# A fused graph block on one core: logits matmuls at other slots of the step, and row maximum, shift and base computed on DVE instead of ACT

## What was changed

The three logits matmuls that a step makes for the pair after next or the one behind it move from slots 8, 13 and 15 to slots 6, 10 and 13. The fourth stays at slot 1. The maximum of a row over its two halves, negated (`nmax`), was made on ACT with three small instructions ahead of each tile's exponential; it is now one DVE instruction behind the second `take_in` (`top_of`). Two further small values, `shift` and `base`, made on ACT behind the exponential, are made by two DVE instructions in `origin`, behind `nearest`. Two new semaphores carry them to ACT. On POOL, `moments` of a coming pair moves ahead of `scale` and of the second tile's `second_parts`.

```diff
--- before.py
+++ after.py
@@ -106,8 +106,6 @@
         msq = sb("msq", [P, 2])
         var = sb("var", [P, 4])
         mx = sb("mx", [P, 4, 2])
-        nmx0 = sb("nmx0", [P, 4])
-        rise = sb("rise", [P, 4])
         nmax = sb("nmax", [P, 4])
         shift = sb("shift", [P, 4])
         base = sb("base", [P, 4])
@@ -206,6 +204,8 @@
         ks_ready = sem("ks_ready")
         lg_full = sem("lg_full")
         lg_copied = sem("lg_copied")
+        nmax_ready = sem("nmax_ready")
+        base_ready = sem("base_ready")
         ex_done = sem("ex_done")
         q2_ready = sem("q2_ready")
         st_read = sem("st_read")
@@ -656,12 +656,12 @@
                         second_parts(there[0])
                     density(n, there[1])
                     shortfall(n, there[1])
+                    if g >= 0 and g + 2 < NP:
+                        moments(G + 2)
                     if n and g >= 2:
                         scale(g - 2, spread_1, scale_1)
                     if n:
                         second_parts(there[1])
-                    if g >= 0 and g + 2 < NP:
-                        moments(G + 2)
                 if n == 0:
                     pool.wait_ge(tp_full, ring["turn", last_in_xf, 7] + 1)
                     pl.memset(xf_nat[:, :, D:D1], 1.0).then_inc(xf_ones, 1)
@@ -740,24 +740,16 @@
             def exps(T):
                 k = T % 4
                 one = slice(k, k + 1)
-                act.wait_ge(lg_copied, 2 * T + 2)
-                sc.activation(nmx0[:, one], mx[:, k, 0:1], ACT.Identity, scale=-1.0)
-                sc.activation(rise[:, one], mx[:, k, 0:1], ACT.Relu, bias=mx[:, k, 1:2], scale=-1.0)
-                sc.drain()
-                sc.activation(nmax[:, one], rise[:, one], ACT.Identity, bias=nmx0[:, one], scale=-1.0)
-                sc.drain()
+                act.wait_ge(nmax_ready, T + 1)
                 sc.activation(exps_of(T), exps_of(T), ACT.Exp, bias=nmax[:, one], scale=1.0,
                               accum_out=zrow[:, one]).then_inc(ex_done, 1)
-                act.wait_ge(poly_ready, T // 2 + 1)
-                sc.activation(shift[:, one], nmax[:, one], ACT.Identity, bias=nmean[:, one], scale=-1.0)
-                sc.drain()
-                sc.activation(base[:, one], shift[:, one], ACT.Identity, bias=poly[:, k, 0:1], scale=-1.0)
 
             def guess(n, T):
                 k = T % 4
                 one, part = slice(k, k + 1), poly[:, k, :]
                 act.wait_ge(ex_done, T + 1)
                 sc.activation(lnz[:, one], zrow[:, one], ACT.Ln, scale=1.0 / N)
+                act.wait_ge(base_ready, T + 1)
                 sc.drain()
                 sc.activation(ell[:, one], lnz[:, one], ACT.Identity, bias=shift[:, one], scale=1.0
                               ).then_inc(ell_ready, 1)
@@ -1088,6 +1080,20 @@
                                 ps_lg[:], 1.0, None, ALU.mult, ALU.max, accum_out=mx[:, k, half:half + 1]
                                 ).then_inc(lg_copied, 1)
 
+            def top_of(T):
+                k = T % 4
+                v.drain()
+                v.tensor_scalar(nmax[:, k:k + 1], mx[:, k, 0:1], mx[:, k, 1:2], -1.0, ALU.max, ALU.mult
+                                ).then_inc(nmax_ready, 1)
+
+            def origin(T):
+                k = T % 4
+                dve.wait_ge(poly_ready, T // 2 + 1)
+                v.tensor_tensor(shift[:, k:k + 1], nmean[:, k:k + 1], nmax[:, k:k + 1], ALU.subtract)
+                v.drain()
+                v.tensor_tensor(base[:, k:k + 1], poly[:, k, 0:1], shift[:, k:k + 1], ALU.subtract
+                                ).then_inc(base_ready, 1)
+
             def squares(G):
                 dve.wait_ge(tp_out, ring["form", G, 0] + 1)
                 for j in range(2):
@@ -1335,9 +1341,13 @@
                 first = [tile_no(n, 0, j) for j in range(2)]
                 take_in(first[0], 0)
                 take_in(first[0], 1)
+                top_of(first[0])
                 squares(NP * n)
                 take_in(first[1], 0)
                 take_in(first[1], 1)
+                top_of(first[1])
+                for T in first:
+                    origin(T)
                 squares(NP * n + 1)
                 for g in range(NP + 2 + n):
                     G = NP * n + g
@@ -1351,7 +1361,10 @@
                         under(here[0])
                         if new:
                             take_in(there[0], 1)
+                            top_of(there[0])
                         nearest(here[0])
+                        if new:
+                            origin(there[0])
                         if n and g >= 3:
                             norm_2(g - 3)
                         if new:
@@ -1359,6 +1372,7 @@
                         under(here[1])
                         if new:
                             take_in(there[1], 1)
+                            top_of(there[1])
                     if g >= NP and n:
                         norm_2(g - 3)
                         rectify(g - 3)
@@ -1372,6 +1386,8 @@
                             norm_1(g - 2)
                         continue
                     nearest(here[1])
+                    if new:
+                        origin(there[1])
                     if n and g >= 3:
                         rectify(g - 3)
                     border_value(G)
@@ -1665,11 +1681,11 @@
                 logits(n, 1, 1, 0)
                 for g in range(NP + 2 + n):
                     for s in range(16):
-                        if g + 2 < NP and s == 8:
+                        if g + 2 < NP and s == 6:
                             logits(n, g + 2, 0, 0)
+                        if g + 2 < NP and s == 10:
+                            logits(n, g + 2, 0, 1)
                         if g + 2 < NP and s == 13:
-                            logits(n, g + 2, 0, 1)
-                        if g + 2 < NP and s == 15:
                             logits(n, g + 2, 1, 0)
                         if chunk(n, g, s + 2):
                             turns(*chunk(n, g, s + 2))
```

## What the kernel has to compute

```python
def _top_p_attention(X, W1, W2, W3):
    q = X @ W1.T @ W2.T
    k = X @ W3.T
    probs = softmax(q @ k.T)                      # 4096 x 4096
    idx = argsort(-probs); sp = take_along_axis(probs, idx)
    keep_sorted = cumsum(sp) - sp < 0.9           # smallest set of entries that holds 0.9
    A = probs * mask
    return A / A.sum(-1, keepdims=True)

R = (S + I) / rowsum;  Xf = Xa = X
for n in range(2):
    A = _top_p_attention(Xa, W1, W2, W3)
    Xf = R @ Xf
    Xa = A @ Xa
    Z = Z + Xf @ U1[n].T + Xa @ U2[n].T
x = x + layernorm(X + Z) * ln_g + ln_b
h = relu(layernorm(x)); Wh = h @ W
e = leaky_relu(e_src[:, None] + e_dst[None, :]); masked softmax over the edges
out = x + alpha @ Wh
```

## The kernel as it stood

| | |
|---|---|
| median of 3 runs | 2550.34 us (2546.19 to 2557.63) |
| profiled execution | 2553.14 us, span 2551.3 us |
| busy share of the span | PE 80%, DVE 80%, ACT 73%, POOL 30% |
| chain that ended last | PE 33%, DVE 23%, ACT 18%, issue 11%, DVE's queue 9% |
| PE idle before the logits matmuls (L1506) | 195.4 us, 188.9 us of it released by DVE's `take_in` (L1087) |
| PE idle before the transposes (L1550) | 114.4 us, 114.1 us of it released by ACT's `turn_out` (L854) |
| DVE idle before `take_in` (L1087) | 122.5 us, 118.3 us of it released by the logits (L1506) |
| DVE idle before `under` (L1165) | 68.5 us, 60.4 us of it released by ACT's `border2` (L845) |

### Profiler output for the unedited kernel

How to read it: one execution, slowest core, us unless ns; L and a number is a source line. 1 busy time by engine, 2 the same in 40 slices (tenths; PEclk the granted TensorE clock), 3 DMA queues, 4 the chain that set the end, 5 groups by cost and what they waited for, 6 DMA issues and landing times.

```text
span 2551.3 us, 44283 instructions
## 1 busy us (share of the span) xinstructions
PE 2041.6 (80%) x15407; PEld 1788.0 (70%) x15407; DVE 2050.3 (80%) x3882; ACT 1852.5 (73%) x2915; POOL 772.4 (30%) x1545
## 2 busy tenths in 40 slices
PE   6389999999899993487887786868488882899898
PEld 3168877888787891276776676767377881888888
DVE  4798888888888803988798888888988744999996
ACT  3978888788877637999877797878389621666665
POOL 3243233232433202433444343423244301111110
PEclk9689999999999996699988898989799895999999
DMA  3012222222222341022333332332133336455451
GB/s 95 4 53 91 95 93 90 83 95 92 86 91 89 101 134 27 4 87 75 74 58 77 73 82 59 68 86 62 35 79 83 104 79 202 178 196 186 176 198 57
DMA packets 77104, 235.89 MB, mean 92 GB/s; under 512 B 11424, under 2 KB 56352, under 8 KB 56352
## 3 DMA queue, kind: packets, MB, share of 16 engines
q1 hardware_dynamic: 76080, 232.50, 30.5%
q10 hardware_dynamic: 752, 0.16, 0.0%
HBM read 220.30 MB, written 12.34 MB: 91 GB/s over the span
## 4 chain that ended last, share of the span: by engine, by line
PE 33%; DVE 23%; ACT 18%; issue 11%; DVEq 9%; ACTq 3%; DMA 2%; SPq 0%; POOL 0%; POOLq 0%
PE ps_lg L1506 5%; PE ps_tp L1550 4%; PE ps_r L1560 4%; PE ps_r L1575 4%; PE ps_a L1575 4%; ACT unread L782 4%; PE ps_a L1560 4%; ACT e_ring L749 3%; DVE cand L1172 3%; DVEq L1418 3%; DVE e_ring L1408 3%; DVE w_buf L1165 3%; DVE e_ring L1087 3%; DVEq L1234 2%; PE ps_r L1710 2%
## 5 line engine op out<-in xcount | busy, mean ns | idle before, releaser
L854 ACT COPY at_ring<-ps_tp 128x512 f32<-128x512 f32 x512 | 288.8, 579 | 296.2 <-PE ps_tp L1550 291.7
L1506 PE MATMUL ps_lg<-k_t,q_cur 64*128 64x512 f32 x1024 | 291.5, 693 | 195.4 <-DVE e_ring L1087 188.9
L782 ACT ACTIVATE unread<-e_ring,minus,rate 128x4096 uint8<-128x4096 f32 x108 | 410.6, 3802 | 4.6
L1550 PE MATMUL ps_tp<-ident,e_ring 128*128 128x128 f32 x1728 | 280.8, 288 | 114.4 <-ACT at_ring L854 114.1
L1087 DVE TENSOR_SCALAR_CACHE_REDUCE e_ring<-ps_lg 128x2048 f32<-128x2048 f32 x108 | 247.5, 2292 | 122.5 <-PE ps_lg L1506 118.3
L1172 DVE MAX8 cand<-w_buf 128x8 f32<-128x256 f32 x1024 | 340.1, 411 | 0.1
L1550 PEld LDWEIGHTS ps_tp<-ident,e_ring 128*128 128x128 f32 x1728 | 207.4, 147 | 184.3 <-ACT at_ring L854 137.3
L573 POOL TENSOR_SCALAR tgt<-zrow 128x1 f32<-128x1 f32 x64 | 128.5, 2008 | 609.4 <-ACT e_ring L749 487.2
L1506 PEld LDWEIGHTS ps_lg<-k_t,q_cur 64*128 64x128 f32 x1024 | 98.4, 206 | 299.0 <-DVE e_ring L1087 194.4
L1165 DVE SCALAR_TENSOR_TENSOR w_buf<-e_ring,hi 128x4096 f32<-128x4096 f32 x54 | 242.2, 4485 | 68.5 <-ACT hi L845 60.4
L1291 DVE SCALAR_TENSOR_TENSOR e_ring<-e_ring,vst 128x4096 f32<-128x4096 f32 x43 | 191.3, 4482 | 20.7 <-issue 20.7
(11 more groups left out here) (363 smaller groups left out, 4897.1 us busy)
## 6 DMA issues: line engine op xcount, KB each, us to landing
adj_ring<-in_adjt SPq DMA_DIRECT2D x128, 1024.0 KB, 5.1
e_ring<-in_adj SPq DMA_DIRECT2D x16, 2048.0 KB, 7.9
adj_ring<-in_adj SPq DMA_DIRECT2D x16, 2048.0 KB, 7.6
q_cur<-q_scratch SPq DMA_DIRECT2D x64, 64.0 KB, 2.5
e_ring<-in_x SPq DMA_DIRECT2D x4, 512.0 KB, 6.8
z_scratch<-z_out SPq DMA_DIRECT2D x16, 128.0 KB, 1.8
k_t<-z_scratch SPq DMA_DIRECT2D x16, 128.0 KB, 2.1
k_t<-in_x SPq DMA_DIRECT2D x16, 128.0 KB, 2.3
```

The source lines that it names most:

```text
L782: sc.activation(unread[:], exps_of(T), (ACT.Relu, ACT.Sign)[kind], bias=minus1[:], scale=rate[:, k:k + 1], accum_out=sums[:, k, kind:kind ...
L854: sc.copy(at_ring[:, i % 4, :], ps_tp[:, use % 2, :]).then_inc(tp_out, 1)
L1506: mm = t_.matmul(ps_lg[:, u, 512 * c:512 * c + 512], q_cur[rows, g % 2, P * j:P * j + P], k_t[rows, col:col + 512], start=True, stop=True)
L1550: mm = t_.transpose(bank[:, P * i:P * i + P], exps_of(T)[:, P * blk:P * blk + P], ident[:])
```

## On the chip

Slower: a run takes 2.6% more time than it did.

The changed kernel takes 2618.72 us (median of 4, 2612.59 to 2622.62) against 2550.69 us before: 1.026 times as long, 95% interval 1.023 to 1.0294, so about 68 us slower.

The account below looks back on a forecast made before the run. The first pass was taken as a loop of PE and ACT, the second as paced by DVE in most steps. Plus about 15 us, and plus 24 less some 19 us, summed to plus 20 us: 2570 us, range 2515 to 2605.

Parts of the forecast that it names:

- the coupling at slot 10: PE at slot 10 must now wait for the next step's first take_in, ending at 541.8, when PE arrives already.
- The work moved from ACT to DVE: ACT's small rounds around each exponential go, 1.7 us of a tile's chain; DVE gets 1.2 us more a step.
- The first-pass loop: PE from slot 10 to slot 1's logits, then DVE's list: 53 us, losing 1 us a step, about 15 us.
- The second pass: Late DVE holds up PE's slots 10 to 12: 1.5 us on 16 steps, 24 us, less some 19 us from ACT.
- The case for the other side: Coupling seldom last, no DVE wait for slot 13's logits, ACT's shorter chain in every step: 2505 us; faster 0.3.

## Afterwards

### Why the prediction had the direction right and the size wrong

**Main cause.** A step handles one pair of tiles, and PE goes through 16 slots in it. The logits call that moves from slot 13 to slot 10 makes PE wait, three slots earlier, for DVE's first `take_in` of the next step, and PE's list is in order, so everything behind it waits too. That call alone, moved in the kernel before, takes 2642.0 us against 2549.4 us, plus 92.6 us. The rest of the change is a gain: with the logits where they were, the new DVE instructions and POOL's order give 2530.55 us, minus 19 us.

The two parts add up to 72 to 74 us, near the 68 us measured, but that is luck, since they do not add up in either pass. With the three calls moved and nothing else, the first pass is 14.9 us longer and the second 71.3 us; with the DVE and POOL part alone they are 13.8 and 12.3 us shorter. Together they are 29.6 and 32.2 us longer. In the first pass the gain is lost and more, in the second it is worth three times as much.

The prediction said 2570 us, 2515 to 2605; the kernel took 2618.72. It named the coupling at slot 10, but put both passes too low: plus 15 us for the first and plus 5 us for the second, where 29.6 and 32.2 us were measured.

**The work moved from ACT to DVE: right for DVE, too high for ACT in the second pass.** The prediction priced it at 1.2 us of DVE a step, and as a gain of 1.7 us of chain a tile on ACT. Three steps of the second pass that follow each other and end in the long `settle`, in which DVE hardly waits, went from 69.8 to 70.9 us with this part alone, so 1.1 us. On ACT the gain shows where ACT bounds: the first pass fell from 52.5 to 51.4 us a step. The prediction gave this gain away in the first pass, where it was indeed lost, and counted 19 us in the second, where this part alone gained 12.3 us.

**The first-pass loop: right in kind, half in size.** The prediction closed a loop of PE's work from slot 10 to the logits of slot 1 and DVE's list behind them, 53 us a step, and so 15 us for the pass. Measured: 54.5 us and 29.6 us. DVE's part is as forecast: from `take_in` at 532.41 to the logits at 561.88 it is 29.5 us. PE's part is 25.0 us, from 507.41 to 532.41, where the prediction had 23.4 us. The step that failed here is that PE's work keeps its price when a wait is put ahead of it. PE's timeline, the changed kernel and then the kernel before with only the logits moved:

```profile
561.88 3.54 PE L1522 MATMUL ps_lg<-k_t,q_cur 64*128 64x512 f32 x8 [3.98 <-DVE e_ring L1079]
```

```profile
556.16 1.99 PE L1506 MATMUL ps_lg<-k_t,q_cur 64*128 64x512 f32 x8 [2.66 <-DVE e_ring L1087]
```

and the granted clock in the changed kernel, columns as before (stretch, length, PE busy, clock, DMA share, GB/s):

```profile
557.90:561.80 3.90, 0.01 (x1) 1.00 0.00 0
561.90:565.40 3.50, 3.50 (x9) 0.54 0.08 19
565.50:600.00 34.50, 33.60 (x272) 1.00 0.29 98
```

PE stands idle for 4 us and then makes the logits at a clock of 0.54, mostly its lower level of 1.2 GHz. Between 200 and 800 us there are 11 such waits, 3.9 to 4.3 us long, and behind all of them the logits took 3.1 to 3.7 us. With the logits moved but the maxima still on ACT, PE came later and waited 2.7 to 3.2 us; there the logits took 1.99 us in four cases of 11 and 2.4 to 3.8 us in the others. The four steps with 1.99 us took 52.1 to 52.2 us, the others 53.8 to 54.7 us: at full clock the loop is as short as a step of the kernel before (52.5 us in the mean), so what the first pass loses against that kernel is lost with the clock. So ACT's shorter chain did not shorten the step: PE arrived sooner, waited longer, and paid with its clock. The Trainium skill has this of TensorE ("TensorE: Matmul & The Clock Gate", "HAM oscillation — how this bites in real kernels"): where PE waits long between bursts it is throttled and the next burst starts slow. The trace agrees, 0.54 against 1.00.

**The second pass: the step that failed most.** The prediction put 1.5 us on each of 16 steps for the held-up slots and took 19 us back, plus 5 us in all. Measured: plus 32.2 us. The six steps of this pass that end in `settle` (settle steps) grew by 42.0 us together, 5.2 to 9.0 us each, and the other nine shrank by 9.8 us. The prediction knew that PE could not do slots 10 to 12 meanwhile, but asked only what this does to ACT, put too low a price on it, and averaged over unlike steps.

Two things follow from those slots. First, ACT waits for PE's transposes of slot 10, 19.2 us in the middle one of the three settle steps that follow each other. So its `hi` comes late, and DVE waits for it and then for the logits of slot 1:

```profile
1431.86 4.48 DVE L1171 SCALAR_TENSOR_TENSOR w_buf<-e_ring,hi 128x4096 f32<-128x4096 f32 x1 [2.50 <-ACT hi L837]
...
1439.24 2.29 DVE L1079 TENSOR_SCALAR_CACHE_REDUCE e_ring<-ps_lg 128x2048 f32<-128x2048 f32 x1 [2.88 <-PE ps_lg L1522]
```

In these three steps the two waits are 2.8 and 5.2, 2.5 and 2.9, 1.6 and 4.2 us; in the kernel before DVE waited for neither there. With the 1.1 us of new DVE work they make 9.0, 6.5 and 6.9 us, of the 9.0, 6.5 and 7.4 us by which the steps grew.

Second, the products of slot 11 free the buffer of the given matrix, and what PE makes at the slot's end lets SyncE's list go on; the next load leaves after them. The chain of waits of that step in the changed kernel:

```profile
1411.01 3.78 PE ps_lg L1522 x8
...
1420.99 0.33 SPq L387
...
1421.36 0.43 SPq L389
...
1421.84 12.90 DMA adj_ring<-in_adjt
...
1434.78 1.16 PE ps_a L1591 x8
...
1437.27 1.94 PE ps_lg L1522 x8
...
1439.24 2.29 DVE e_ring L1079
```

From PE's release at 1411.01 the way to the logits of slot 1, and so to DVE, is a DMA, for which PE waits 1.4 us here and 25.9 us in the whole kernel. Two runs show that this matters: with the first matrix load put ahead of the stores in SyncE's list, and the logits left at slot 10, PE did not wait for it at all and the kernel took 2588.48 us, 30 us less, with 28 us of it in the second pass (1020.4 to 992.8). The settle steps gave back 15.5 us of their 42.0 us; the three above still took 74.7 to 75.1 us, with DVE waits of 2.4 to 2.6 us for `hi` and 1.25 us for the logits. So the load is the smaller part of what they lost, and PE's and ACT's held-up work the larger. With the logits at slot 12, behind slot 11's work, the three settle steps fell to 71 us, without either wait, and the kernel took 2547.57 us. At slot 11, still ahead of that work, it took 2619.62 us, as at slot 10.

**The case for the other side** was a coupling that seldom comes last, with ACT's gain in every step, 2505 us. In the first pass of the changed kernel DVE stood 5.1 to 5.2 us in front of the logits of slot 1 in each of steps 2 to 14, so the coupling came last each time. What ACT's gain is worth without the coupling was measured with the logits left in place, 2530.55 us.

**What stays open.** With the call at slot 11 the first pass has steps as long as at slot 10, through another loop (PE and ACT, with a chunk at half clock after an idle of 2.85 us). That no logits are left at slot 8 to shorten that idle time fits the traces (2.15 us and mostly full clock with the calls where they were), but no run moved that call back by itself. With the call at slot 12 the kernel is still 17 us slower than with all calls where they were, 27.1 us more in the first pass and 13.0 us less in the second; the share of the calls at slots 6 and 13 in this was not measured. Nor did a run put back POOL's order alone.

### What to carry to other kernels

A wait moved forward in an engine's list moves everything behind it: write down what those slots release on the other engines, DMA queues included, since the slot that frees a load's buffer, lets a store go or feeds a waiting engine can be worth more than its own 2 us. Price a new wait with the clock that follows it, since PE can give back a saved microsecond as idle time, and then more in slow matmuls. And work out long and short steps apart: an average over steps of which some have slack and some have none hides the ones that pay.

### What the runs showed of the hardware that was not expected

- **A small store holds back a large load.** In the first pass a 1 MB load of the matrix lands 5.0 us (before) and 5.1 us (changed) after its issue, in the median. Behind the 1 KB store of `ends` it took 12.9 us in the settle step above, and 15.4 us with the logits at slot 11; put ahead of the stores, 5.4 us. The other store ahead of it, of 128 KB, landed 1.7 us after its issue in that settle step. In the kernel before the load took 13.6 to 14.4 us behind the same stores in the three settle steps, but PE did not wait for it there. The Trainium skill has it that a transfer whose last dimension is not contiguous becomes one descriptor per element ("DMA: Bandwidth & Descriptors", "Rules for kernel authors"), which for this store of 1 KB would be 256 pieces of 4 bytes, an estimate. The DMA view of 1420.5 to 1435 us agrees, with 304 packets under 512 B of 619. The DMA engines moved 39 GB/s from 1426 to 1431.5 us, at a busy share of 0.76, and 338 GB/s behind that:

```profile
DMA packets 619, 1.66 MB, mean 115 GB/s; under 512 B 304, under 2 KB 432, under 8 KB 432
```

- **PE's clock fell after short waits, and not always.** In the first pass an idle time of 2.7 to 3.3 us was followed by logits of 1.99 to 3.8 us, one of 3.9 to 4.3 us by slow ones in all 11 cases of the changed kernel (3.1 to 3.7 us). Steps of the same work differ by up to 3 us within one execution (52.1 to 54.7 us with only the logits moved).
- **A small instruction of POOL can take microseconds while DVE works on a whole tile.** In the changed kernel `msq` of 128x2 took 4.46 us, from 507.35, and ended with DVE's `under`, which ran from 507.27 for 4.48 us; others of its kind take 0.2 us. No run here shows that it cost time.
